# Second expert layer: weights split in the first expert stage and gathered as ready pairs, and a final sum without its bias product

## The diff under test

- In the first expert stage, one unit of the second layer's weights (w1 or w2 of one expert, 128x1024) is loaded, split and stored in each tile; the last unit is repeated to the end. DRAM tables get a row of high part, rest and bias. The stage's output has one buffer instead of two, and SyncE's loop is written out.
- The second expert stage is a function of its own. Each tile's buffer (even or odd) takes high part, rest and bias in one gather of w1 and one of w2. The gather is left out where the tile two ahead of it had the same expert. There are no weight splits, and the output bias is added as in the first layer.
- The first weight split at the end of the second routing stage is gone, and so are the gates laid out by expert.
- `combine` has no bias product and no index copy, eight buffers instead of four, and no loop registers.

```diff
+W1ROW = 2 * 1024 + 2
+WROW = 2 * 1024 + D
...
-            pool.wait_ge(S.slotted, 5 + BASE)
-
-            row = bass.IndirectOffsetOnAxis(ap=G.wrow[:, 0:1], axis=0)
-            pool.indirect_dma_start(out=E.w1[:, :, :].rearrange("p c f -> p (c f)"), out_offset=None,
-                                    in_=w[pre + "W1"], in_offset=row).then_inc(S.sw_w1_first, 16)
-            pool.indirect_dma_start(out=E.w2[:, :], out_offset=None, in_=w[pre + "W2"],
-                                    in_offset=row).then_inc(S.sw_w2_first, 16)
+                    pool.tensor_tensor(G.X[:, t], G.X[:, t], brow[0], ALU.add).then_inc(S.x_biased, 1)
+            pool.wait_ge(S.slotted, 6 + BASE)
+            if shared:
+                for dst, table, sem in ((E.w1, G.bw1_dram, S.sw_w1_first), (E.w2, G.bw2_dram, S.sw_w2_first)):
+                    pool.indirect_dma_start(out=dst[0][:, :].bitcast(F32), out_offset=None, in_=table,
+                                            in_offset=bass.IndirectOffsetOnAxis(ap=G.wnew[:, 0:1], axis=0)
+                                            ).then_inc(sem, 16)
+            else:
+                row = bass.IndirectOffsetOnAxis(ap=G.wrow[:, 0:1], axis=0)
+                pool.indirect_dma_start(out=E.w1[:, :, :].rearrange("p c f -> p (c f)"), out_offset=None,
+                                        in_=w[pre + "W1"], in_offset=row).then_inc(S.sw_w1_first, 16)
+                pool.indirect_dma_start(out=E.w2[:, :], out_offset=None, in_=w[pre + "W2"],
+                                        in_offset=row).then_inc(S.sw_w2_first, 16)
...
-                sl.did(dve.memset(same[:, 0:1], 0.0))
-                sl.do(dve.tensor_tensor(same[:, 1:NST], bg.bucket[:, 1:NST], bg.bucket[:, 0:NST - 1], ALU.is_equal))
+                lag = 2 if shared else 1
+                sl.did(dve.memset(same[:, 0:lag], 0.0))
+                sl.do(dve.tensor_tensor(same[:, lag:NST], bg.bucket[:, lag:NST], bg.bucket[:, 0:NST - lag],
+                                        ALU.is_equal))
                 sl.do(dve.scalar_tensor_tensor(out=G.wnew[:, :], in0=same[:, :], scalar=float(EXPERTS * P),
...
-        y = ph.sb("y", [P, 2, 2, D])
-        if biased:
-            b2 = ph.sb("b2", [P, 2, D])
+        y = ph.sb("y", [P, 2, D])
+        b2 = ph.sb("b2", [P, 2, D])
+        later, later_h, later_l = (ph.sb("later" + n, [P, 1024], F32R if n else F32) for n in ("", "_h", "_l"))
...
+            units = [w["B_W1"], w["B_W2"]]
+            split = [a.rearrange("(n p) f -> p n f", p=P) for a in (G.bw1_dram, G.bw2_dram)]
+            sp.dma_start(G.bw1_dram[:, 2 * 1024:], w["B_b1"]).then_inc(S.tails_out, 16)
+            for e in range(EXPERTS):
+                sp.dma_start(G.bw2_dram[e * P:(e + 1) * P, 2 * 1024:], w["B_b2"][e].partition_broadcast(P)
+                             ).then_inc(S.tails_out, 16)
+
             def store(g, u):
+                sp.wait_ge(S.later_lo, done(g - 1) + BASE)
+                n = min(g, 2 * EXPERTS - 1)
+                sp.dma_start(later[:, :], units[n // EXPERTS].rearrange("(e p) f -> e p f", p=P)[n % EXPERTS]
+                             ).then_inc(S.later_in, 16)
+                sp.wait_ge(S.later_lo, done(g) + BASE)
+                for k, part in enumerate((later_h, later_l)):
+                    sp.dma_start(split[n // EXPERTS][:, n % EXPERTS, k * 1024:(k + 1) * 1024],
+                                 part[:, :].bitcast(F32)).then_inc(S.later_out, 16)
                 sp.wait_ge(S.y_ready, done(g, 2) + BASE)
-                sp.dma_start(ys_dram[:, bass.ds(g, 1), :, :].rearrange("p a j d -> p (a j) d"),
-                             y[:, u]).then_inc(stored[u], 16)
-
-            loop(sp, NST, store)
+                sp.dma_start(ys_dram[:, g], y[:, :, :]).then_inc(stored[u], 16)
+            for g in range(NST):
+                store(g, g % 2)
+            sp.wait_ge(S.later_out, 32 * NST + BASE)
+            sp.wait_ge(S.tails_out, 16 * (EXPERTS + 1) + BASE)
             for u in range(2):
                 sp.wait_ge(stored[u], 16 * ((NST + 1 - u) // 2) + BASE)
...
                 split_w2(g)
+                act.wait_ge(S.later_in, g * 16 + 16 + BASE)
+                act.wait_ge(S.later_out, g * 32 + BASE)
+                act.activation(later_h[:, :], later[:, :], ACT.Copy).then_inc(S.later_hi, 1)
...
-                dve.wait_ge(stored[u], (g - u) * 8 + BASE)
-                if biased:
-                    dve.wait_ge(b2_in[u], (g - u) * 8 + 16)
+                dve.wait_ge(stored[1 - u], (g - u) * 8 + 16 * u + BASE)
+                dve.wait_ge(b2_in[u], (g - u) * 8 + 16)
                 for j in range(2):
                     dve.wait_ge(S.y_done, g * 2 + j + 1 + 2 * LEAD + BASE)
-                    if biased:
-                        dve.tensor_tensor(y[:, u, j], psY[j][:, :], b2[:, u], ALU.add).then_inc(S.y_ready, 1)
-                    else:
-                        dve.tensor_copy(y[:, u, j], psY[j][:, :]).then_inc(S.y_ready, 1)
+                    dve.tensor_tensor(y[:, j], psY[j][:, :], b2[:, u], ALU.add).then_inc(S.y_ready, 1)
...
                 rest_w2(g)
+                dve.wait_ge(S.later_hi, g + 1 + BASE)
+                dve.tensor_tensor(later_l[:, :], later[:, :], later_h[:, :], ALU.subtract).then_inc(S.later_lo, 1)
...
+    RING = 8
     with Phase(nc, "combineB_") as ph:
-        b2 = ph.sb("b2", [EXPERTS, D])
...
+        @block.gpsimd
+        def _(pool):
+            for t in range(NT):
+                if t >= RING:
+                    pool.wait_ge(x_ready, t - RING + 1 + BASE)
+                for k in range(TOPK):
+                    pool.indirect_dma_start(
+                        out=y[:, t % RING, k], out_offset=None, in_=G.ys_dram,
+                        in_offset=bass.IndirectOffsetOnAxis(ap=G.place[:, k * NT + t:k * NT + t + 1], axis=0)
+                        ).then_inc(y_in[t % RING], 16)
+
+        @block.vector
+        def _(dve):
+            for t in range(NT):
+                dve.wait_ge(y_in[t % RING], 32 * (t // RING + 1))
+                dve.scalar_tensor_tensor(out=G.X[:, t], in0=y[:, t % RING, 0], scalar=G.gate[:, t, 0:1], in1=G.X[:, t],
+                                         op0=ALU.mult, op1=ALU.add).then_inc(x_first, 1)
+                dve.wait_ge(x_first, t + 1 + BASE)
+                dve.scalar_tensor_tensor(out=G.X[:, t], in0=y[:, t % RING, 1], scalar=G.gate[:, t, 1:2], in1=G.X[:, t],
+                                         op0=ALU.mult, op1=ALU.add).then_inc(x_ready, 1)
+            for t in range(NT):
+                sp.wait_ge(x_ready, t + 1 + BASE)
+                sp.dma_start(rows[:, t], G.X[:, t]).then_inc(stored, 16)
+            sp.wait_ge(stored, 16 * NT + BASE)
...
+class SplitExperts:
+
+
+    def __init__(self, nc, ctx, F):
+        def sb(name, shape, dt=F32):
+            return ctx.enter_context(nc.sbuf_tensor(f"experts{name}", shape, dt))
+        self.F = F
+        self.w1, self.w2 = ([sb(n, [P, width], F32R)] for n, width in (("B__w1", W1ROW), ("B__w2", WROW)))
+        self.xs = sb("B__xs", [P, 2, 2, D])
+
+
+def split_experts(nc, G, w, E):
+
+
+    F = E.F
+    FC = F // P
+    HI, LO, TAIL = 0, DC * F, 2 * DC * F
+    with Phase(nc, "expertsB_") as ph:
...
+        @block.gpsimd
+        def _(pool):
+            def gather(dst, table, index, sem, **bound):
+                pool.indirect_dma_start(out=dst, out_offset=None, in_=table,
+                                        in_offset=bass.IndirectOffsetOnAxis(ap=index, axis=0), **bound
+                                        ).then_inc(sem, 16)
+            bound = dict(bounds_check=EXPERTS * P - 1, oob_is_err=False)
+            for g in range(1, NST):
+                u = g % 2
+                if g >= 2:
+                    pool.wait_ge(S.t_done, g - 1 + BASE)
+                    for j in range(2):
+                        gather(E.xs[:, u, j], G.hn_dram, G.tok[:, 2 * g + j:2 * g + j + 1], xs_in[u])
+                    pool.wait_ge(S.h_lo, (g - 1) * FC + BASE)
+                gather(E.w1[u][:, :].bitcast(F32), G.bw1_dram, G.wnew[:, g:g + 1], w1_in[u], **bound)
+                if g >= 2:
+                    pool.wait_ge(S.y_ready, (g - 1) * 2 + BASE)
+                gather(E.w2[u][:, :].bitcast(F32), G.bw2_dram, G.wnew[:, g:g + 1], w2_in[u], **bound)
+
+        @block.sync
+        def _(sp):
+            for g in range(NST):
+                sp.wait_ge(S.y_ready, g * 2 + 2 + BASE)
+                sp.dma_start(ys_dram[:, g], y[:, g % 2]).then_inc(stored[g % 2], 16)
+        @block.scalar
+        def _(act):
+            def split_x(g):
+                act.wait_ge(S.t_done, g + 1 + BASE)
+                if g >= 2:
+                    act.wait_ge(S.hid_done, (g - 1) * FC + BASE)
+                act.activation(xh[:, g % 2], psT[:, :, :], ACT.Copy).then_inc(S.x_hi, 1)
+
+            def hidden(g):
+                u = g % 2
+                for f in range(FC):
```

(214 more changed lines are left out.)

1 line of the change is left out of this document (removed).

## What the kernel has to compute

```
# first (D=512, H=1024)
h = gelu(einsum('nd,edh->enh', xf, W1) + b1[:, None, :])
o = einsum('enh,ehd->end', h, W2) + b2[:, None, :]
y = einsum('ne,end->nd', comb, o)          # comb: the two gates of a token
# second (D=512, F=256)
hs = gelu(einsum('td,nfd->ntf', t, sw1) + sb1)
shared = einsum('ntf,ndf->td', hs, sw2) + sb2.sum(axis=0)
hr = gelu(einsum('td,efd->etf', t, rw1) + rb1[:, None, :])
oe = einsum('etf,edf->etd', hr, rw2) + rb2[:, None, :]
out = x + shared + einsum('etd,te->td', oe, cw)
```

## The kernel as it stood

| what | value |
| --- | --- |
| time, median of 3 (lowest, highest) | 2886.87 us (2883.19, 2889.04) |
| the profiled execution: time, span | 2882.53 us, 2880.8 us |
| granted clock, mean | 0.927 |
| busy: PE, DVE, ACT, POOL | 2257.8, 1767.0, 1089.4, 1038.5 us |
| first expert stage, 1300 to 1400 us: PE, DVE, ACT busy; clock | 100.00, 62.66, 58.70 us; 1.00 |
| second expert stage, 2660 to 2700 us: PE, DVE, ACT, POOL busy; clock | 34.28, 29.29, 24.38, 26.16 us; 1.00 |
| the same, share of time that the DMA engines are busy; rate | 0.53; 173 GB/s |
| tokens gathered to xs, 2660 to 2780 us | 30 gathers for 15 tiles |
| issue of a tile's output store on the SyncE queue | 1307.81 us, 0.37 us |
| a 512 KB load of another stage (nmean_adj), issue to landing | 3.5 us |
| rec_dram scatters on GpSimd in another stage: 256, busy and idle | 273.2 us and 85.7 us |

### Its profile

How to read it: one execution, slowest core, us unless ns; L and a number is a source line. 1 busy time by engine, 2 the same in 40 slices (tenths; PEclk the granted TensorE clock), 3 DMA queues, 4 the chain that set the end, 5 groups by cost and what they waited for, 6 DMA issues and landing times. The chain is left out here.

```text
span 2880.8 us, 44128 instructions
## 1 busy us (share of the span) xinstructions
PE 2257.8 (78%) x13736; PEld 1868.1 (65%) x13736; DVE 1767.0 (61%) x3045; ACT 1089.4 (38%) x2345; POOL 1038.5 (36%) x1110
## 2 busy tenths in 40 slices
PE   3069788666663996499999995989899879697885
PEld 2059776544442784499999984878699467396771
DVE  7964446399996663566666655667521368444775
ACT  0021211187775332366566651221222312324650
POOL 0377777366664300222222323200000027303654
PEclk9999988899998998699999997999899989799995
DMA  3031134400003221242322514211200010202545
GB/s 124 0 121 49 57 139 152 164 7 8 7 7 147 92 89 59 88 155 72 126 101 84 200 48 139 81 59 44 84 23 15 16 52 30 96 16 89 191 144 190
DMA packets 103181, 242.11 MB, mean 84 GB/s; under 512 B 35801, under 2 KB 40665, under 8 KB 100513
## 3 DMA queue, kind: packets, MB, share of 16 engines
q1 hardware_dynamic: 65840, 150.05, 14.6%
q0 software_dynamic: 37232, 90.62, 10.0%
HBM read 239.67 MB, written 79.56 MB: 111 GB/s over the span
## 5 line engine op out<-in xcount | busy, mean ns | idle before, releaser
L2749 POOL DMA_INDIRECT rec_dram<-rec,rec_place x256 | 273.2, 1067 | 85.7 <-issue 79.1
L690 PE MATMUL graph_psA<-graph_cols,graph_row 128*128 128x512 f16 x384 | 120.4, 397 | 149.3 <-DVE graph_row L663 117.3
L1793 PE MATMUL expertsA__psH<-expertsA__xh,expertsA__w1h 128*128 128x256 f32 x736 | 208.5, 283 | 9.5 <-DVE expertsA__w1l L1733 7.1
L1793 PE MATMUL expertsA__psH<-expertsA__xh,expertsA__w1l 128*128 128x256 f32 x736 | 207.6, 282 | 0.0
L1793 PE MATMUL expertsA__psH<-expertsA__xl,expertsA__w1h 128*128 128x256 f32 x736 | 207.4, 282 | 0.0
L660 DVE TENSOR_SCALAR graph_cols<-graph_number,graph_rec 128x512 f16<-128x512 f16 x384 | 172.1, 466 | 0.0
L599 POOL TENSOR_TENSOR graph_bias<-graph_hot,graph_rec 128x256 f32<-128x256 f16 x192 | 129.9, 677 | 83.7 <-DVE graph_hot L656 51.0
L1805 PE MATMUL expertsA__psY<-expertsA__w2h,expertsA__hh 128*128 128x512 f32 x368 | 147.9, 402 | 5.9 <-issue 5.9
L1793 PEld LDWEIGHTS expertsA__psH<-expertsA__xh,expertsA__w1h 128*128 128x128 f32 x736 | 140.4, 191 | 11.1 <-issue 7.3
L1805 PE MATMUL expertsA__psY<-expertsA__w2l,expertsA__hh 128*128 128x512 f32 x368 | 145.9, 396 | 0.0
L1805 PE MATMUL expertsA__psY<-expertsA__w2h,expertsA__hl 128*128 128x512 f32 x368 | 145.8, 396 | 0.0
(11 more groups left out here) (631 smaller groups left out, 7220.6 us busy)
## 6 DMA issues: line engine op xcount, KB each, us to landing
ys_dram<-expertsA__y SPq DMA_DIRECT2D x23, 512.0 KB, 2.8
ys_dram<-expertsB__y SPq DMA_DIRECT2D x23, 512.0 KB, 2.9
nmean_adj<-adj_dram SPq DMA_DIRECT2D x16, 512.0 KB, 3.5
av_dram<-aproj_av SPq DMA_DIRECT2D x8, 528.0 KB, 3.1
attn_v<-av_dram SPq DMA_DIRECT2D x8, 528.0 KB, 6.9
X<-in_x SPq DMA_DIRECT2D x1, 4096.0 KB, 18.2
rec_dram<-rec,rec_place POOLq DMA_INDIRECT x256
xh_dram<-lin_xh SPq DMA_DIRECT2D x8, 512.0 KB, 2.6
```

Source lines behind the costliest of these rows:

```text
L690: pe.matmul(psA[n][:, :], row16[:, n, i], cols[:, n, i], start=(i == 0), stop=(i == 1))
L1793: mm = pe.matmul(psH[(u * FC + f) % RING][:, 0:BLK], a[:, c, n], b[:, c], start=(c + k == 0), stop=(c == DC - 1 and k == 2))
L2749: pool.indirect_dma_start(out=G.rec_dram, out_offset=bass.IndirectOffsetOnAxis(ap=G.rec_place[:, j:j + 1], axis=0), in_=G.rec[:, j], in_of ...
```

## Measured

Slower: a run takes 8.1% more time than it did.

After the change the kernel takes 3120.25 us, median of 4 runs (3111.17 to 3128.67), against 2885.52 us before; ratio 1.0812, 95% interval 1.0775 to 1.0848. The profiled execution has a span of 3126.6 us against 2880.8, 245.8 us more; it is the slowest of the four (3128.67 us), so differences read from the traces come out some 11 us larger than the one between the medians, 234.7 us.

A forecast was written before the change was run, and what follows sets the result against it. TensorE's waits were to bound the first expert stage, DMA load the second, GpSimd the final sum. First stage +25, second +5, final sum -9 and routing -2 give +19 us: 2905 us, range 2868 to 2935.

The forecast's parts named there:

- 189 us of full DMA load ... I take +5 us: Second expert stage: 47 MB of gathers take 154 us at 305 GB/s, stores 35 us more; stage taken as 5 us slower.
- could give back some 25 of 180 us: Second expert stage: without weight splits on ScalarE and DVE, TensorE, 86% busy, could save some 25 of 180 us.
- where I had 35: Second expert stage: weight gathers of 2.36 MB, fetched some 15 times, were to move 35 MB.
- First expert stage, +25 us forecast: First expert stage: the added copy waits for a late load, so TensorE waits 1.1 us on 22 tiles, +25 us.
- more where stores and weight gathers share the engines: First expert stage: TensorE's wait of about 1 us a tile would be longer where those transfers share engines; no separate size.
- Final sum, -9 us forecast: Final sum: GpSimd sets the pace; without the index copy and its waits 3.4 us a tile becomes near 2.8, -9 us.
- Routing stage, -2 forecast: End of the second routing stage: the first weight split goes, -2 us.

## Review

### Why the prediction was wrong

I forecast 2905 us (2868 to 2935), slower; slower was right, and the size was not: 3120.25 us. The direction came from a loss in the first expert stage, while most of the loss came by a path that the forecast did not hold.

**The main cause: the order of GpSimd's list in the second expert stage.** The token gathers of tile g+1 stand behind the w2 gather of tile g, and that one waits until DVE has read out the outputs of tile g-2, which free its buffer. TensorE, in its own list, transposes the tokens of tile g+1 ahead of the hidden products of tile g and the outputs of tile g-1. So output g-2, w2 gather, tokens of g+1, transposes, hidden products of g, output g-1 form a ring, and a tile takes the whole of it, 18.2 us in the mean from 2707 to 3053 us, although two buffers of each kind stand ready. With nothing changed but the tokens gathered earlier, ahead of the weight gathers of the tile before theirs, the kernel took 2948.6 us, 171.6 less, and the stage fell from 391.2 to 216.3 us; that is 73% of the 234.7 us by which the change was slower. With the weight bytes removed and the order kept it took 3100.6 us, and TensorE still waited 161.5 us for tokens. Before the change the tokens of a tile stood ahead of the w2 gather of the tile before; that gather waited for DVE's w2 split, 1.4 us at a time in the middle of the stage, and TensorE did not wait for tokens.

The change turned round a second order, in TensorE's list: before it the hidden products of a tile ran ahead of the transposes of the next, and now behind them. No run puts that back. An estimate from one turn of the timeline: their 3.8 us would then run beside the gathers, and a ring of about 14.6 us would be left of 18.4.

The Trainium skill, PSUM — Partial Sum Buffer, Engine vs sequencer instructions, says that the queues of ScalarE, VectorE and GpSimd are strictly first in, first out. The trace agrees: GpSimd sat idle 15.23 us at the weight gather that it issued at 2826.94, and issued the tokens 0.30 us behind it, while the transposes that free the tokens' buffer had begun at 2796.1. The Trainium skill, Perfetto Trace Analysis, Optimization Strategy, says that a gap repeated on the engine that should be saturated can mean too little SBUF or PSUM for the next tile. Here the gap came 21 times, and buffers were not its cause: it went from 189.0 to 18.7 us in total with the same buffers and another order.

**The step that failed: "189 us of full DMA load ... I take +5 us".** I priced the second expert stage by throughput alone, TensorE's work against the bytes, and did not follow what each gather waits for. It came out at +199 us, and the DMA load was not even the 189 us that I had: the DMA engines were busy for 0.39 of 391.2 us, some 153 us, and 14 pairs of weight gathers moved 33.0 MB (28.3 of them from the third tile on) where I had 35. In parts: -20.5 us from the kernel before to the one with the tokens first and no weights fetched from the third tile on (171.7 against 192.2); +44.6 us for the weights' bytes with the order mended; +174.9 us for the order. My "could give back some 25 of 180 us" is near the first part, but no run takes the splits away and leaves the fetches as they were. Taken the other way round, the order is worth 195.4 us with no weights fetched (367.1 against 171.7), and the bytes 24.1 in the ring. Even the mended stage takes 216.3 us with the DMA engines busy 0.70 of the time, some 151 us: 2.36 MB for a tile with a new expert come in bursts, and the buffers let them start only about one tile ahead. That last reason is argued from the list, not shown.

**The clock made it worse.** TensorE did the same products with 199.87 us busy at a mean granted clock of 0.71 in the stage as changed, 172.01 at 0.87 with the tokens first, and 154.44 at 0.98 with no weights fetched as well. In the ring it waited up to 12 us a tile, and behind a wait it came back at the lower of its two levels (1.2 and 2.4 GHz): after 9.96 us of idle the granted clock was 0.50 from 2835.39 to 2839.00 us, and 1.00 from 2839.10 to 2843.80. Two hidden products with xh together took 0.63 us in the first of these stretches and 0.40 in the second. Some of the ring's 18 us are that.

**First expert stage, +25 us forecast, +53 measured; mechanism right, size off.** I had the added copy end 0.9 us too late for TensorE's chunk 4, with the load landing 3.5 us after its issue. The copy started 4.7 us after the load's issue (1423.05 to 1427.73), and TensorE waited 1.74 us a tile, 36.6 us in all. The rest of the +53 is 16.3 us that TensorE was busy longer with the same number of products, at a mean granted clock of 0.96 against 0.98; the forecast had no term for that. With the load issued behind the stores of the unit ahead the wait was gone, the busy time back to within 3.4 us of before, the stage 33.0 us shorter and the kernel 25.0 us faster by the medians. Of the 20.2 us that then remained against before, 16.4 were waits for tokens and for w1's rest that the change as it is does not have; they come near what I had left to a half sentence ("more where stores and weight gathers share the engines"), and that this sharing makes them is not shown.

**Final sum, -9 us forecast, -9 measured** (55.6 to 46.8 us): 2.9 us a tile where I had 2.8 from GpSimd's pace without the index copy. No run separates that from the eight buffers and the missing bias product. **Routing stage, -2 forecast, +2 measured** for all between the two expert stages: nothing was gained there.

### What to carry to other kernels

When a stage gets new buffers, write down for each gather what it waits for and what stands behind it in the same engine's list, and then follow the list of the engine that consumes it. If the two lists close a ring over one tile, each tile takes the time of the ring, and neither the busy shares nor the bytes tell it. Gathers go out in the order in which they are needed, those that wait longest last; one line's move was worth 172 us here. A load that a busy engine waits for is issued as soon as its buffer is free, not behind a store that waits for something else (25 us of the kernel here).

### What the runs showed of the hardware

- The 28.3 MB of weights that the run without fetches leaves out (software queue 86.94 MB against 115.25) cost 24 us in the ring and 44.6 us with the order mended. With the tokens first the stage moved 245 GB/s in the mean, and 40 us stretches of it reached 307 and 317 GB/s with the DMA engines busy 0.88 and 0.85 of the time.
- Behind 9.96 us of idle TensorE's granted clock was 0.50 for 3.6 us, and then 1.00. Means of the second expert stage: 0.97 before the change, 0.71 in the ring, 0.87 with the tokens first, 0.98 with no weights fetched as well.
- A token gather's time from issue to landing had a median of 3.5 us in the ring with no weights fetched and 5.5 us with them.
